# Sixteen batches in groups of 2, 4, 4, 2, 2, 2 instead of 2, 4, 4, 4, 2, with the engines' stages in a new order

**Profile.** One profiled execution on the slowest core, in us unless ns is written; L12 is line 12 of the kernel. 1 busy time (PEld: TensorE's weight loads), 2 busy tenths in 40 slices (PEclk: granted clock), 3 DMA queues, 4 the chain that ended last, 5 costly groups with the idle time before them and its releaser, 6 DMA issues.

```text
span 396.1 us, 6007 instructions
## 1 busy us (share of the span) xinstructions
PE 384.1 (97%) x2057; PEld 339.8 (86%) x2057; DVE 233.5 (59%) x696; ACT 180.0 (45%) x517; POOL 145.0 (37%) x162
## 2 busy tenths in 40 slices
PE   7999999999999999999999999999999999999990
PEld 3778979899989888898999888899998889899990
DVE  6885525352655785656465425477554346768795
ACT  4635422452354452444554215354544244545785
POOL 1223203330572475146155333124543541222532
PEclk9999999999999999999999999999999999999997
DMA  7901201010010000002022001010100000000101
GB/s 236 314 9 53 53 2 53 2 53 2 27 53 2 0 16 6 25 34 85 0 79 82 0 2 56 24 55 0 55 1 2 27 0 28 26 2 26 57 20 59
DMA packets 16373, 16.10 MB, mean 41 GB/s; under 512 B 1564, under 2 KB 11036, under 8 KB 16344
## 3 DMA queue, kind: packets, MB, share of 16 engines
q1 hardware_dynamic: 16056, 15.20, 12.5%
q10 hardware_dynamic: 288, 0.52, 0.5%
HBM read 11.53 MB, written 4.19 MB: 40 GB/s over the span
## 4 chain that ended last, share of the span: by engine, by line
PE 94%; DVE 2%; ACT 1%; DMA 1%; issue 1%; SPq 0%; DVEq 0%; ACTq 0%
PE left L321 15%; PE left L320 15%; PE left L319 15%; PE right_pair L319 9%; PE right_pair L321 9%; PE right_pair L320 9%; PE wide L319 4%; PE wide L321 4%; PE wide L320 4%; PE turn L1276 2%; PE tail L321 2%; PE tail L320 2%; PE tail L319 2%; DMA Z<-in_adjT 1%; PE left L1107 0%
## 5 line engine op out<-in xcount | busy, mean ns | idle before, releaser
L698 POOL TENSOR_TENSOR adapt<-adapt 128x256 f32<-128x256 f32 x32 | 23.6, 739 | 80.1 <-ACT adapt L570 79.6
L669 POOL TENSOR_TENSOR y0T_lo<-xt_in,y0T_hi 128x512 fp32r<-128x512 f32 x16 | 20.7, 1296 | 40.6 <-ACT y0T_hi L501 40.6
L676 POOL TENSOR_TENSOR U_lo<-Z,U_hi 128x512 fp32r<-128x512 f32 (+1 forms) x20 | 21.5, 1076 | 37.8 <-ACT U_hi L525 37.8
L517 ACT ACTIVATE Z_hi<-right_pair 128x128 fp32r<-128x128 f32 x64 | 17.5, 274 | 39.1 <-PE right_pair L321 38.9
L658 POOL TENSOR_TENSOR x_lo<-x_in,x_hi 128x512 fp32r<-128x512 f32 x14 | 18.2, 1297 | 43.7 <-ACT x_hi L494 43.7
L570 ACT ACTIVATE adapt<-tail,a 128x256 f32<-128x256 f32 x60 | 25.0, 468 | 11.8 <-PE tail L321 11.7
L319 PE MATMUL left<-U_hi,A3T_hi 128*128 128x512 f32 (+2 forms) x80 | 28.4, 355 | 0.0
L321 PE MATMUL left<-U_hi,A3T_lo 128*128 128x512 f32 (+2 forms) x80 | 28.1, 351 | 0.0
L321 PE MATMUL left<-Z_hi,A3T_lo 128*128 128x512 f32 (+2 forms) x80 | 28.0, 350 | 0.0
L319 PE MATMUL left<-Z_hi,A3T_hi 128*128 128x512 f32 (+2 forms) x80 | 27.9, 349 | 0.0
L320 PE MATMUL left<-U_lo,A3T_hi 128*128 128x512 f32 (+2 forms) x80 | 27.9, 349 | 0.0
(11 more groups left out here) (271 smaller groups left out, 1213.1 us busy)
## 6 DMA issues: line engine op xcount, KB each, us to landing
xt_in<-in_xT SPq DMA_DIRECT2D x16, 256.0 KB, 3.0
x_in<-in_x SPq DMA_DIRECT2D x15, 256.0 KB, 3.0
out<-late SPq DMA_DIRECT2D x12, 256.0 KB, 2.4
late<-in_adjP SPq DMA_DIRECT2D x4, 256.0 KB, 6.2
out<-late SPq DMA_DIRECT2D x8, 128.0 KB, 1.8
Z<-in_adjT SPq DMA_DIRECT2D x3, 256.0 KB, 6.1
x_in<-in_x ACTq DMA_DIRECT2D x1, 256.0 KB, 2.9
Z<-in_adjT ACTq DMA_DIRECT2D x1, 256.0 KB, 4.4
```

The source lines that it names most:

```text
L669: nc.gpsimd.tensor_tensor(yT[0][1][:, n % 2, :], xt_in[:, n % GB, :], f32(yT[0][0][:, n % 2, :]), ALU.subtract).then_inc(xts_low, 1)
L676: nc.gpsimd.tensor_tensor(U[1][:, t, columns], flat(Z1[:, t, z, :]), f32(U[0][:, t, columns]), ALU.subtract).then_inc(u_low, 1)
L698: nc.gpsimd.tensor_tensor(parts[:, 0, :, :], parts[:, 0, :, :], parts[:, 1, :, :], ALU.add).then_inc(adapt_sum, 1)
```

**Old kernel.**

| | before |
|---|---|
| time, median of 3 runs | 397.83 us (397.3 to 397.88) |
| the profiled execution: time, span | 397.88 us, 396.1 us |
| PE busy | 384.1 us (97%) |
| DVE busy | 233.5 us (59%) |
| ACT busy | 180.0 us (45%) |
| POOL busy | 145.0 us (37%) |
| chain that ended last, by engine | PE 94%, DVE 2%, ACT 1%, DMA 1%, issue 1% |

**Task.**

```python
# x: (16, 512, 128), adj: (512, 512)
def layer0(x, adj, alpha, w, d, fc_in_w, fc_in_b):
    h = einsum('bnd,ed->bne', x, fc_in_w) + fc_in_b
    alph = sigmoid(alpha)[:, None]
    w_eff = w * clip(d, 0, 1) @ w.T
    for _ in range(8):
        ax = einsum('nm,bmd->bnd', adj, h)
        h = h + 1/8 * (alph * 0.5 * (ax - h) + h @ w_eff - h + x)
    return h

def layer1(x, adj, node_vec1, node_vec2, W, b):
    adaptive = softmax(relu(node_vec1 @ node_vec2), axis=1)
    outputs = [x]
    for a in (adj, adj, adaptive):
        s = sum(a, axis=1)[None, :, None]
        outputs += [x * s, x * s * s]
    return concatenate(outputs, axis=2) @ W + b

x = layernorm(x + layer0(x, ...))
out = layernorm(x + layer1(x, ...))
```

**Patch.** The third group of four batches becomes two groups of two. Groups of two fill half of the four slots of Z and U: group 3 takes slots 0 and 1, group 4 slots 2 and 3, group 5 slots 0 and 1. `R` of a group waits for the last earlier group that used its slots (`new_user`), not for the group just before. `ORDER` is the same up to `hb` of group 0, moves single entries until the last half of `W` of group 1, and from there differs for each engine; of the old and the new list, the part from the last `R` on is shown.

```diff
-    SIZES = (2, 4, 4, 4, 2)
+    SIZES = (2, 4, 4, 2, 2, 2)
...
-    FIRST_SLOT = [GB - SIZES[0]] + [0] * (G - 1)
+    FIRST_SLOT = [GB - SIZES[0]] + [0] * (G - 3) + [GB - SIZES[-2], 0]
...
-                 ("R", 15, 3), ("out@SP", 3, 1), ("T@PE+ACT", 3, 3), ("sd1@ACT", 3, 3), ("ss2@ACT", 3, 1),
-                 ("W", 3, 2, 1), ("T@DVE", 3, 3), ("O1", 4, 0), ("sq2", 3, 2), ("out@ACT+DVE", 3, 1),
-                 ("sd1@DVE", 3, 3), ("ss2@DVE", 3, 2), ("O1", 4, 1), ("ss2@ACT", 3, 2), ("W", 3, 3, 0), ("O1", 4, 2),
-                 ("nr2", 3, 2), ("O1", 4, 3), ("W", 3, 3, 1), ("out", 3, 2), ("sq1", 4, 0), ("O2", 4, 0),
-                 ("ss1", 4, 0), ("O2", 4, 1), ("sd1", 4, 0), ("T", 4, 0), ("sq2", 3, 3), ("sq1", 4, 1),
-                 ("ss2@DVE", 3, 3), ("ss1@DVE", 4, 1), ("O2", 4, 2), ("T", 4, 1), ("ss1@ACT", 4, 1), ("sq1", 4, 2),
-                 ("sd1", 4, 1), ("ss2@ACT", 3, 3), ("O2", 4, 3), ("ss1@DVE", 4, 2), ("nr2", 3, 3), ("T", 4, 2),
-                 ("ss1@ACT", 4, 2), ("sq1", 4, 3), ("out@SP", 3, 3), ("sd1@DVE", 4, 2), ("ss1", 4, 3),
-                 ("sd1@ACT", 4, 2), ("W", 4, 0, 0), ("sd1@DVE", 4, 3), ("out@SP", 4, 0), ("T@PE+ACT", 4, 3),
-                 ("W", 4, 1, 0), ("out@ACT+DVE", 3, 3), ("T@DVE", 4, 3), ("W", 4, 2, 0), ("sq2", 4, 0),
-                 ("sd1@ACT", 4, 3), ("ss2@DVE", 4, 0), ("nr2", 4, 0), ("out@SP", 4, 1), ("ss2@DVE", 4, 1),
-                 ("out@DVE", 4, 0), ("W", 4, 3, 0), ("ss2@ACT", 4, 0), ("sq2", 4, 1), ("ss2@ACT", 4, 1),
-                 ("sq2", 4, 2), ("out@ACT", 4, 0), ("ss2", 4, 2), ("nr2", 4, 1), ("sq2", 4, 3), ("out@ACT+DVE", 4, 1),
-                 ("nr2", 4, 2), ("ss2", 4, 3), ("nr2", 4, 3), ("out", 4, 2), ("out", 4, 3)]
...
+                 ("sd1@DVE", 4, 3), ("R@PE+DVE", 15, 2), ("nr2", 4, 0), ("R", 15, 3), ("out@ACT+DVE", 4, 0),
+                 ("nr2", 4, 1), ("O1", 5, 0), ("W@ACT", 4, 2, 0), ("O1", 5, 1), ("O1", 5, 2), ("sq2", 4, 2),
+                 ("sd1@ACT", 4, 3), ("O1", 5, 3), ("ss2", 4, 2), ("out@ACT", 4, 1), ("W", 4, 3, 0), ("out@DVE", 4, 1),
+                 ("sq2", 4, 3), ("O2", 5, 0), ("nr2", 4, 2), ("O2", 5, 1), ("T", 5, 0), ("ss2", 4, 3), ("sq1", 5, 0),
+                 ("O2", 5, 2), ("nr2", 4, 3), ("out@SP", 4, 2), ("splitxT@SP", 13), ("ss1@DVE", 5, 0), ("T", 5, 1),
+                 ("ss1@ACT", 5, 0), ("sd1", 5, 0), ("sq1", 5, 1), ("out@ACT", 4, 2), ("W", 5, 0, 0), ("out@SP", 4, 3),
+                 ("ss1@DVE", 5, 1), ("O2", 5, 3), ("T", 5, 2), ("ss1@ACT", 5, 1), ("sq1", 5, 2), ("sd1", 5, 1),
+                 ("out@ACT", 4, 3), ("ss1", 5, 2), ("W", 5, 1, 0), ("out@DVE", 4, 2), ("sq1", 5, 3), ("out@SP", 5, 0),
+                 ("ss1@DVE", 5, 3), ("out@DVE", 4, 3), ("T", 5, 3), ("sq2", 5, 0), ("sd1", 5, 2), ("ss1@ACT", 5, 3),
+                 ("out@SP", 5, 1), ("splitxT@SP", 14), ("sd1@DVE", 5, 3), ("ss2@DVE", 5, 0), ("W", 5, 2, 0),
+                 ("ss2@ACT", 5, 0), ("sd1@ACT", 5, 3), ("sq2", 5, 1), ("ss2@DVE", 5, 1), ("nr2", 5, 0),
+                 ("out@DVE", 5, 0), ("nr2", 5, 1), ("out@SP", 5, 2), ("ss2@DVE", 5, 2), ("W", 5, 3, 0),
+                 ("ss2@ACT", 5, 1), ("out@ACT", 5, 0), ("sq2", 5, 2), ("ss2@ACT", 5, 2), ("nr2", 5, 2),
+                 ("out@ACT+DVE", 5, 1), ("sq2", 5, 3), ("out@ACT", 5, 2), ("ss2", 5, 3), ("out@DVE", 5, 2),
+                 ("nr2", 5, 3), ("out", 5, 3), ("splitxT@SP", 15)]
...
+        def slot_user(g, slot):
+
+            return max((o for o in range(g) if slot in range(*slots_of(o).indices(GB))), default=None)
+
+        def new_user(g, b):
+
+            user = slot_user(g, FIRST_SLOT[g] + b)
+            return None if b and slot_user(g, FIRST_SLOT[g] + b - 1) == user else user
...
-                if (g > 1 and b == 0 or g == 1 and b == FIRST_SLOT[0]) and t == 0:
-                    act.wait_ge(left_drained, left_at[("O1", g - 1, NT - 1)] + 1)
+                if new_user(g, b) is not None and t == 0:
+                    act.wait_ge(left_drained, left_at[("O1", new_user(g, b), NT - 1)] + 1)
...
-                if g > 1 and b == 0 or g == 1 and b == FIRST_SLOT[0]:
-                    dve.wait_ge(left_drained, left_at[("O2", g - 1, t)] + 1)
+                if new_user(g, b) is not None:
+                    dve.wait_ge(left_drained, left_at[("O2", new_user(g, b), t)] + 1)
```

More of the change, by code:

```diff
@@ L216, in graph_resnorm_kernel @@
                  ("O2", 0, 2), ("splitx", 6), ("softn", 2), ("O2", 0, 3), ("wp",), ("R", 4, 0), ("softe", 3),
[3 rows of a table removed]
[3 rows of a table added]
                  ("W", 0, 0, 0), ("R", 5, 0), ("R", 5, 1), ("sq2", 0, 0), ("R", 5, 2), ("T", 0, 2), ("y1", 6),
                  ("splitxT", 6), ("sd1", 0, 1), ("splitx", 7), ("R", 5, 3), ("W", 0, 1, 0), ("ss1", 0, 2),
[49 rows of a table removed]
[15 rows of a table added]
+                 ("W@DVE", 1, 3, 0), ("O1", 2, 1), ("W@PE+DVE+POOL", 1, 3, 1), ("O1", 2, 2), ("W@ACT", 1, 3, 1),
[3 rows of a table added]
+                 ("out@ACT+DVE", 1, 2), ("y1@ACT", 11), ("sd1@ACT", 2, 0), ("W@DVE+POOL", 2, 0, 0), ("out@DVE", 1, 3),
@@ new lines, in graph_resnorm_kernel @@
+                 ("y1@DVE", 11), ("T@DVE", 2, 1), ("R@PE", 10, 1), ("y1@PE", 11), ("W@PE", 2, 0, 0),
+                 ("splitx@ACT+SP", 12), ("ss1@ACT", 2, 1), ("W@ACT", 2, 0, 0), ("T@ACT", 2, 1), ("O2@PE", 2, 2),
[3 rows of a table added]
+                 ("T@PE", 2, 2), ("W@PE+ACT+DVE", 2, 1, 0), ("ss1@DVE", 2, 3), ("T@DVE", 2, 2), ("R", 10, 2),
+                 ("sq1", 2, 3), ("T@ACT", 2, 2), ("sd1@ACT", 2, 2), ("y2@PE+DVE", 11), ("nr2", 2, 0),
+                 ("R@DVE", 10, 3), ("splitx@SP", 13), ("out@SP", 1, 2), ("out@SP", 1, 3), ("out@SP", 2, 0),
@@ new lines, in graph_resnorm_kernel @@
+                 ("splitxT@ACT+POOL", 11), ("W@POOL", 2, 1, 0), ("y2@ACT", 11), ("splitx@ACT", 13), ("R@ACT", 10, 3),
+                 ("W@PE+DVE", 2, 1, 1), ("R@PE", 10, 3), ("splitx@DVE", 12), ("splitx@DVE", 13), ("R@PE+DVE", 11, 0),
+                 ("out@DVE", 2, 0), ("R@PE", 11, 1), ("W@PE+DVE", 2, 2, 0), ("ss2@DVE", 2, 1), ("R@DVE", 11, 1),
+                 ("R@PE", 11, 2), ("T@PE", 2, 3), ("splitxT@ACT+POOL", 12), ("out@ACT", 2, 0), ("R@ACT", 11, 0),
+                 ("W@ACT+POOL", 2, 1, 1), ("splitx@POOL", 12), ("ss1@ACT", 2, 3), ("sq2", 2, 1),
@@ new lines, in graph_resnorm_kernel @@
+                 ("W@ACT+POOL", 2, 2, 0), ("sd1@ACT", 2, 3), ("T@ACT", 2, 3), ("R@ACT", 11, 1), ("R@ACT", 11, 2),
[8 rows of a table added]
+                 ("ss1@ACT", 3, 1), ("sd1@ACT", 3, 1), ("out@ACT", 2, 2), ("splitx@DVE+SP", 14), ("splitxT@SP", 11),
+                 ("out@SP", 2, 1), ("R@ACT+DVE", 12, 1), ("sq1", 3, 2), ("ss1@DVE", 3, 2), ("ss2@DVE", 2, 3),
+                 ("sd1@DVE", 3, 0), ("sd1@DVE", 3, 1), ("nr2", 2, 3), ("T@DVE", 3, 2), ("W@PE", 3, 0, 0),
+                 ("R@PE", 12, 1), ("T@PE", 3, 2), ("R@PE", 12, 2), ("R@PE", 12, 3), ("O2", 3, 3), ("out@DVE", 2, 2),
@@ new lines, in graph_resnorm_kernel @@
+                 ("W@DVE", 3, 0, 0), ("ss2@DVE", 3, 0), ("R@DVE", 12, 2), ("R@DVE", 12, 3), ("y1@PE+DVE", 13),
+                 ("y2@PE+DVE", 13), ("sd1@DVE", 3, 2), ("ss1@DVE", 3, 3), ("nr2", 3, 0), ("splitx@SP", 15),
+                 ("splitxT@SP", 12), ("out@SP", 2, 2), ("out@SP", 2, 3), ("out@SP", 3, 0), ("W@PE+DVE", 3, 1, 0),
+                 ("T@PE", 3, 3), ("R@PE+DVE", 13, 0), ("y1@PE", 14), ("R@PE+DVE", 13, 1), ("T@DVE", 3, 3),
+                 ("out@DVE", 2, 3), ("y1@DVE", 14), ("splitxT@ACT+POOL", 13), ("W@ACT+POOL", 3, 0, 0),
[3 rows of a table added]
@@ new lines, in graph_resnorm_kernel @@
+                 ("T@ACT", 3, 3), ("sd1@ACT", 3, 3), ("R@ACT", 13, 0), ("R@ACT", 13, 1), ("out@ACT", 2, 3),
+                 ("W@PE+ACT+DVE", 3, 2, 0), ("sq2", 3, 1), ("ss2@DVE", 3, 1), ("sd1@DVE", 3, 3), ("splitx@DVE", 15),
+                 ("R@PE+DVE", 13, 2), ("out@DVE", 3, 0), ("R@PE+DVE", 13, 3), ("W@PE+DVE", 3, 3, 0), ("out@SP", 3, 1),
[3 rows of a table added]
+                 ("ss1@DVE", 4, 1), ("nr2", 3, 2), ("out@SP", 3, 2), ("splitxT@ACT+POOL", 14), ("out@ACT", 3, 0),
+                 ("W@POOL", 3, 2, 0), ("splitx@ACT", 15), ("R@ACT", 13, 2), ("ss2@ACT", 3, 1), ("R@ACT", 13, 3),
[4 rows of a table added]
@@ new lines, in graph_resnorm_kernel @@
+                 ("sd1@DVE", 4, 1), ("out@SP", 3, 3), ("R@PE", 14, 2), ("T@PE", 4, 1), ("O2@PE", 4, 3),
+                 ("W@PE+DVE", 4, 0, 0), ("T@DVE", 4, 1), ("ss1@DVE", 4, 3), ("R@DVE", 14, 2), ("sd1@DVE", 4, 2),
+                 ("y1@PE+DVE", 15), ("y2@PE+DVE", 15), ("out@DVE", 3, 2), ("out@SP", 4, 0), ("T@PE+DVE", 4, 2),
+                 ("R@PE+DVE", 14, 3), ("W@PE+DVE", 4, 1, 0), ("ss2@DVE", 4, 0), ("nr2", 3, 3), ("ss2@DVE", 4, 1),
+                 ("T@PE", 4, 3), ("out@SP", 4, 1), ("R@PE+DVE", 15, 0), ("R@PE+DVE", 15, 1), ("T@DVE", 4, 3),
@@ new lines, in graph_resnorm_kernel @@
+                 ("out@DVE", 3, 3), ("splitxT@ACT+POOL", 15), ("sq1", 4, 0), ("R@ACT", 14, 0), ("ss1@ACT", 4, 0),
[3 rows of a table added]
```

(4 more changed lines are left out.)

**Forecast.** TensorE was taken to bound the kernel, busy for 384.1 of 396.1 us. The terms: 397.8 + 0.5 (narrower matmuls) + 0.2 (O1 behind R) - 1.5 (shorter end) = 397.0 us, range 395.7 to 399.3.

**Outcome.** The edit cost 0.94% of the run time.

| | before | after |
|---|---|---|
| time, median | 397.8 us | 401.41 us (401.34 to 401.55) |
| ratio, 95% interval | | 1.0094 (1.0076 to 1.0111) |
| the profiled execution: time, span | 397.88, 396.1 us | 401.55, 399.8 us |
| last matmul starts | 386.42 us | 388.99 us |
| from there to the end of the span | 9.7 us | 10.8 us |

What follows compares the result with a forecast made beforehand.

Steps and rivals of the forecast that it cites:

- the sign: Whole kernel: predicted faster; chances 0.47 for faster by over 0.2%, 0.28 for within 0.2%, 0.25 for slower by over 0.2%.
- TensorE's work hardly changes, 0.5 us: O1 and O2 of the split group: 192 matmuls of 256 columns replace 96 of 512, costing 0.5 us more.
- 0.2 us for O1 right behind the last R: Last group: O1 follows R of the last batch with no stage between and needs its drained result; 0.2 us allowed.
- The end gets 1.5 us shorter: Last group: earlier, two-batch last scaling frees about 1.2 us of ScalarE and may free TensorE's 0.32 us wait; 1.5 us.
- TensorE's wait for the last low part: Near the end: TensorE's only wait of the last half, 0.32 us, which the earlier scaling may free.
- The strongest way to the other side: Four more statistics tiles in the last 60 us, 0.5 us or more waiting between O1 and O2 per two-batch group: 399.5 us.

**Why the prediction was wrong.**

The forecast was 397.0 us, and 401.4 was measured: the sign was wrong. The 3.6 us more have four parts, told here from runs and traces, so that they add up only about. The largest, and the main cause, are waits that the new order brings TensorE in the middle of the kernel: with four entries of the list moved, which takes three of these waits away, the kernel takes 399.7 us, 1.7 less. Two smaller waits cost 0.4 us by the distances between the starts of matmuls. The matmuls of 256 columns take 0.5 us more than those of 512 in their place. About 1.1 us lie at the end, where the time from the last matmul's start is 10.8 us instead of 9.7.

- TensorE's work hardly changes, 0.5 us. This step held: the 192 steps of 256 columns in the changed kernel took 23.0 us, without the one wait among them, where 96 of 512 had taken 22.5. The kernel before with only these narrower matmuls took 0.9 us more, with an interval of 0.5 to 1.3. In its trace they took 23.2 us, and 0.3 of that is a wait that the changed kernel does not have, as a narrower stage also covers less of the wait for the stage before it (one step of 0.39 us instead of 0.12 in the first tile of O2).
- 0.2 us for O1 right behind the last R, and nothing for waits elsewhere in the new order. This step failed. The place it named cost 0.16 us. Four others, not priced, cost 0.41, 0.37, 0.51 and 0.21. In the first three an engine's list had something long or not yet ready (a scaling of four batches, a sum of squares whose squares were still to come) ahead of the small copy or low part that TensorE's next stage waited for. These three orders stand in the new list ahead of the part that the diff prints. In the fourth R waited for the low part of y2, with half a group's work between the two.
- The end gets 1.5 us shorter, as ScalarE's last scaling of the group before comes early. This step failed in sign. The path was right for the kernel before, where the chain of waits leaves TensorE at 382.5 us for ScalarE and runs through that scaling. The scalings did come early (381.49 and 384.46 us), but behind them VectorE was the longer path: in the changed kernel the chain leaves TensorE at 379.5 us, 9.5 us before its last matmul, and stays on VectorE until 391.6. The chain before, then after (start, us, what):

```profile
382.53 0.03 ACT adapt L570
...
383.56 0.90 ACT late L616 x3
...
387.29 0.18 DVE inv L1040
```

```profile
379.52 0.42 DVE hs L1007
...
390.04 1.34 DVE sd L1098 x2
...
391.61 0.69 ACT late L669 x2
```

  VectorE was busy 9.4 of the last 10 us before the last matmul in both kernels, and after it for 6.8 us instead of 5.3. These are the busy times by stretch (PE, PEld, DVE, ACT, POOL; clock; DMA), first of the kernel before, then of the changed one:

```profile
366.40:376.40 10.00, 10.00 (x82) 10.00 (x81) 7.58 (x25) 7.42 (x25) 5.89 (x8) 1.00 0.19 57
376.40:386.40 10.00, 9.68 (x69) 9.31 (x68) 9.43 (x37) 8.25 (x37) 3.77 (x6) 1.00 0.08 26
386.40:396.10 9.70, 0.36 (x3) 0.03 (x1) 5.30 (x24) 4.96 (x25) 2.14 (x3) 0.79 0.18 55
```

```profile
369.00:379.00 10.00, 10.00 (x84) 10.00 (x83) 5.91 (x18) 5.00 (x14) 5.75 (x8) 1.00 0.09 27
379.00:389.00 10.00, 9.48 (x71) 9.28 (x69) 9.36 (x39) 8.70 (x42) 3.65 (x5) 1.00 0.10 29
389.00:399.80 10.80, 0.33 (x2) 0.01 (x1) 6.79 (x26) 4.98 (x24) 2.15 (x4) 0.61 0.17 50
```

  The third column of the busy times is VectorE. It does 1.7 us less in the first stretch (5.91 for 7.58) and 1.5 more in the last: its work comes later, which fits TensorE's doing O2 of the last tile behind W of the first. And TensorE's wait for the last low part grew, from 0.32 to 0.52 us, where the prediction had it go. In the kernel before the scaling had no part in that wait: ScalarE had the high part done at 381.98 us, and VectorE, busy without a gap, came to the low part at 384.25.
- What settles the end and what does not. With the old order from O2 of the last group on, the end took 9.7 us again, but TensorE was 1.5 us later in two new waits for VectorE, and the kernel took 401.9. By this run the longer end was a trade for these waits. The kernel before had both, the short end and no such waits: there the last W of the group of four has two halves of 1.75 us, one among O1 of the last group and one between O1 and O2; of a group of two there is one half in all. That the missing half is why VectorE was late in O2 was read from the two lists and not tested; nor was an order found that has both the short end and no waits. VectorE's added work, 56 instructions and 9.4 us, is a rival that no run here sets apart from its order: with the three waits taken away and the old order at the end the kernel took 400.1 us, where the two gains together would have left 398.6.
- GpSimd's additions, the first suspect, are not the cause: cut short they took 0.9 us off the changed kernel and 1.0 off the kernel before.
- "The strongest way to the other side" was four more tiles of statistics, and waits between O1 and O2 in each group of two, for 399.5 us. The direction was right, and the price too low; the waits came at R, at W and at O1 behind R, not between O1 and O2, and the statistics are VectorE's added work.

**What to carry to other kernels.**

Where one engine is busy 97% of the time, a new order of all engines has to be read whole: for each stage of that engine, follow back what frees its bank or makes its operand, and ask what stands ahead of that small operation in the other engines' lists. Splitting a group keeps the columns but halves the work that covers each wait between dependent stages, and it adds small operations, here 9.4 us on VectorE, to an engine that may be the one that ends last. A scaling that is on the chain is worth no more than the distance to the next longest path, here VectorE's. And before a suspect at the end is called the cause of a difference, take it away in the kernel before as well.

**What the hardware showed.**

Two small VectorE operations with two inputs in SBUF, one behind the other, were each held until the GpSimd addition that ran at the time had ended. A pair of 128x1 operations, which takes 0.35 us at 394.76 and at 396.36, took 1.33, from 390.04 to 391.37; GpSimd's additions ran from 389.95 to 390.67 and from 390.63 to 391.35. With the additions cut to one column the pair took 0.35 us. Reciprocals of such sizes, with one operand, took 0.14 to 0.18 us wherever they fell. The Trainium skill's page "SBUF — State Buffer", section "Who interferes with whom", states that a VectorE instruction with two inputs in SBUF contends with a GpSimd instruction that reads SBUF, that the ports they share are an exclusive lock, and that the order of issue decides who blocks. The trace agrees, with 0.98 us lost in one pair. Not expected was that one pair can lose to two additions in a row: the second starts at 390.63, before the pair's second operation has run.
